# A paired selective scan whose two states both begin through a matmul into PSUM

## The edit

The scan's initial value is the constant zero in every chunk. The carried values are made for all 16 states of a tile in place of the 8 odd ones, and a second one-column matmul adds that of the first state to its own PSUM column.

```diff
--- before.py
+++ after.py
@@ -227,8 +227,8 @@
             s.zero_b = sb("zero_b", [128, 3 * NTB], BF16)
 
             s.d0_f = sb("d0_f", [128, 1], F32)
-            s.a0_f = sb("a0_f", [128, NP], F32)
-            s.carry = sb("carry", [128, 3, NP], BF16)
+            s.a0_f = sb("a0_f", [128, NST], F32)
+            s.carry = sb("carry", [128, 3, NST], BF16)
             s.x_b = sb("x_b", [128, 24, TL], BF16)
             s.du_b = sb("du_b", [128, TL], BF16)
             s.bc32 = sb("bc32", [32, TL], BF16)
@@ -600,10 +600,9 @@
         e.wait_ge(S["st_ev"], (j - NDT) * 2 + 2)
         if j - NDT >= 3:
             e.wait_ge(S["b_mm"], (j - 2) * NP)
-        e.tensor_tensor(
-            s.carry[:, j % 3, :], s.a0_f[:],
-            s.state[:, j % NDT, :].rearrange("p (q n) -> p q n", n=2)[
-                :, :, 1], ALU.mult).then_inc(S["carry"], 1)
+        e.tensor_tensor(s.carry[:, j % 3, :], s.a0_f[:],
+                        s.state[:, j % NDT, :], ALU.mult
+                        ).then_inc(S["carry"], 1)
 
     def gpsimd_cmul(s, e, k):
         S = s.sem
@@ -865,9 +864,10 @@
             if tb == 0 and c > 0:
                 if p == 0:
                     e.wait_ge(S["carry"], j - NDT + 1)
-                e.matmul(s.ps_b[:, k % 2, 1, 0:1], s.eye_b[:],
-                         s.carry[:, j % 3, p:p + 1], start=False, stop=True,
-                         skip_group_check=True)
+                for n in range(2):
+                    e.matmul(s.ps_b[:, k % 2, n, 0:1], s.eye_b[:],
+                             s.carry[:, j % 3, 2 * p + n:2 * p + n + 1],
+                             start=False, stop=True, skip_group_check=True)
         mm.then_inc(S["b_mm"], 1)
 
     def tensor_misc(s, e, k, c, st):
@@ -1167,8 +1167,7 @@
 
         S = s.sem
         n = j - NDT
-        a_odd = s.c_A[:, j % NDT * NST:(j % NDT + 1) * NST].rearrange(
-            "p (q n) -> p q n", n=2)[:, :, 1]
+        a_tile = s.c_A[:, j % NDT * NST:(j % NDT + 1) * NST]
         e.wait_ge(S["sp_ln"], j + 1)
         if n > 0:
             e.wait_ge(S["a0"], n)
@@ -1177,7 +1176,7 @@
         e.wait_ge(S["d0"], n + 1)
         if n > 0:
             e.wait_ge(S["carry"], n)
-        e.activation(s.a0_f[:], a_odd, AF.Exp, scale=s.d0_f[:, 0:1]
+        e.activation(s.a0_f[:], a_tile, AF.Exp, scale=s.d0_f[:, 0:1]
                      ).then_inc(S["a0"], 1)
 
     def scalar_state(s, e, j, half):
@@ -1517,7 +1516,6 @@
 
     def vector_scan(s, e, k):
         S = s.sem
-        c = k // STEPS
         j, p = divmod(k, NP)
         if p % 4 == 0 and j > 0:
             e.wait_ge(S["st_ev"], min(j - 1, NJ - NDT - 1) * 2 + p // 4 + 1)
@@ -1529,13 +1527,11 @@
         e.wait_ge(S["b_mm"], k + 1)
         if k == 0:
             e.wait_ge(S["zero_col"], 1)
-        n = 2 * p
-        init = s.state[:, j % NDT, n:n + 1] if c > 0 else 0.0
         e.tensor_tensor_scan(
             s.h[:, p, :, :].rearrange("p n t -> p (n t)"),
             s.dae_x[:, k % 3, :, :].rearrange("p n t -> p (n t)"),
             s.ps_b[:, k % 2, :, :].rearrange("p n t -> p (n t)"),
-            init, ALU.mult, ALU.add).then_inc(S["scan"], 1)
+            0.0, ALU.mult, ALU.add).then_inc(S["scan"], 1)
 
 
 _NC = None
```

## What the kernel has to compute

```python
delta = softplus(einsum('blr,dr->bld', delta_un, dt_proj_w) + dt_proj_b)
delta_a_exp = exp(einsum('bld,dn->bldn', delta, A))
delta_b_x = einsum('bld,bln,bld->bldn', delta, Bm, x)
def step(state, inp):
    dae, dbx, c = inp
    state = dae * state + dbx
    y = einsum('bdn,bn->bd', state, c)
    return (state, y)
```

## The kernel as it stood

| what | us |
|---|---|
| time, median of 3 runs | 1290.77 (1289.91 to 1291.6) |
| time of the profiled execution | 1286.83 |
| its span | 1285.3 |
| VectorE busy | 1190.1 (93%) |
| ScalarE busy | 989.8 (77%) |
| GpSimd busy | 958.3 (75%) |
| TensorE matmul busy | 940.7 (73%) |
| mean granted TensorE clock | 0.905 of full |

### One profiled run, no edit

How to read it: one execution, slowest core, us unless ns; L and a number is a source line. 1 busy time by engine, 2 the same in 40 slices (tenths; PEclk the granted TensorE clock), 3 DMA queues, 4 the chain that set the end, 5 groups by cost and what they waited for, 6 DMA issues and landing times.

```text
span 1285.3 us, 27617 instructions; the slowest of 8 cores (1274.0 to 1285.3 us)
## 1 busy us (share of the span) xinstructions
PE 940.7 (73%) x8529; PEld 578.0 (45%) x8529; DVE 1190.1 (93%) x615; ACT 989.8 (77%) x1711; POOL 958.3 (75%) x656
## 2 busy tenths in 40 slices
PE   3456666766688996766688997667589998878852
PEld 1344444444445554444454554444355554445421
DVE  1999999999999999999999899999999999999725
ACT  1576766777677899899777698899877798999544
POOL 1976776667986676788996567788997666799932
PEclk9588888888899999888799899888889999998976
DMA  7487788665669974243659875435549965465855
GB/s 109 91 130 142 132 112 152 104 119 97 128 91 201 170 144 83 50 117 79 164 84 169 181 145 91 54 89 120 128 92 165 171 141 104 95 152 147 161 108 157
DMA packets 336430, 159.62 MB, mean 124 GB/s; under 512 B 311216, under 2 KB 319632, under 8 KB 334496
## 3 DMA queue, kind: packets, MB, share of 16 engines
q1 hardware_dynamic: 325680, 133.32, 53.1%
q0 software_dynamic: 10608, 24.55, 11.5%
HBM read 83.29 MB, written 25.23 MB: 84 GB/s over the span
## 4 chain that ended last, share of the span: by engine, by line
DVE 28%; ACT 24%; issue 23%; SPq 8%; POOL 6%; PE 6%; DMA 4%; ACTq 1%; DVEq 0%; POOLq 0%
DVE h L1534 27%; ACT dae_x L1162 11%; ACT dae_x L1160 6%; SPq L485 4%; POOL r_b L722 2%; SPq L440 2%; POOL g L618 2%; PE pa L861 1%; DMA x_b<-xT 1%; PE pb L929 1%; DMA uT<-u_b 1%; ACT delta L1149 1%; SPq L413 1%; DMA w_sl<-wbf 1%; ACT r_b L1199 1%
## 5 line engine op out<-in xcount | busy, mean ns | idle before, releaser
L1534 DVE TENSOR_TENSOR_SCAN h<-dae_x,state,pa 128x1024 bf16<-128x1024 f32 x384 | 862.1, 2321 | 15.1 <-PE pa L861 11.9
L618 POOL TENSOR_TENSOR g<-h,C_rep 128x1024 bf16<-128x1024 bf16 x320 | 678.0, 2126 | 231.7 <-DVE h L1534 223.4
L861 PE MATMUL pa<-diagB,uT 128*128 128x128 bf16 x4096 | 357.0, 232 | 257.8 <-DVE h L1534 236.1
L1160 ACT ACTIVATE dae_x<-delta,c_A 128x512 f32<-128x512 bf16 x512 | 367.2, 717 | 203.0 <-DVE h L1534 202.4
L861 PEld LDWEIGHTS pa<-diagB,uT 128*128 128x128 bf16 x4096 | 272.8, 103 | 446.4 <-issue 433.2
L1162 ACT ACTIVATE dae_x<-delta,c_A 128x511 f32<-128x511 bf16 x512 | 361.8, 707 | 0.0
L1534 DVE TENSOR_TENSOR_SCAN h<-dae_x,pa 128x1024 bf16<-128x1024 f32 x128 | 281.1, 2263 | 4.9 <-PE pa L861 4.4
L929 PE MATMUL pb<-r_b,w_sl 128*128 128x512 bf16 x768 | 199.1, 381 | 8.5 <-DMA w_sl<-wbf 8.5
L821 PE MATMUL pb<-g,eye_b 128*128 128x512 bf16 x320 | 134.3, 420 | 15.1 <-ACT r_b L1199 11.5
L823 PE MATMUL pb<-g,eye_b 128*128 128x512 bf16 x320 | 133.3, 416 | 0.0
L840 PE MATMUL pb<-diagC,hT 128*128 128x128 bf16 x1536 | 132.0, 235 | 0.8 <-DMA hT<-h 0.8
(11 more groups left out here) (176 smaller groups left out, 783.3 us busy)
## 6 DMA issues: line engine op xcount, KB each, us to landing
w_sl<-wbf SPq DMA_DIRECT2D x64, 512.0 KB, 4.4
x_b<-xT POOLq DMA_DIRECT2D x16, 512.0 KB, 9.2
wbf<-wsw POOLq DMA_DIRECT2D x16, 512.0 KB, 6.3
out<-r_b SPq DMA_DIRECT2D x8, 1024.0 KB, 4.3
C_rep<-bcscr SPq DMA_DIRECT2D x20, 256.0 KB, 4.4
out<-r_b POOLq DMA_DIRECT2D x4, 1024.0 KB, 5.7
hT<-h SPq DMA_TRANSPOSE x192, 3.5
out<-diagB SPq DMA_DIRECT2D x4, 512.0 KB, 5.2
```

What stands on the lines that cost most here:

```text
L618: e.tensor_tensor(s.g[:, g % NG, :, :], s.h[:, p, :, :], s.C_rep[:, GP.index(p), :, :], ALU.mult).then_inc(S["cmul"], 1)
L861: mm = e.matmul(s.ps_b[:, k % 2, n, tb * 128:(tb + 1) * 128], s.uT[:, j % 3, tb, :], s.diagB[:, p, tb, n, :], start=True, stop=True, skip_ ...
L1160: e.activation(s.dae_x[:, k % 3, 0, :], s.delta[:, j % 3, :], AF.Exp, scale=s.c_A[:, n:n + 1])
L1534: e.tensor_tensor_scan(s.h[:, p, :, :].rearrange("p n t -> p (n t)"), s.dae_x[:, k % 3, :, :].rearrange("p n t -> p (n t)"), s.ps_b[:, k % ...
```

## Expected

VectorE was taken to bound the kernel where the change acts. Of 22 us saved on scans, 7 and 9 us were counted as kept, 16 us: 1290.8 less 16 gives about 1275 us, range 1267 to 1284.

## Timing with the edit

Faster: a run takes 1.3% less time than it did.

The changed kernel took 1272.62 us (median of 4 runs, 1271.53 to 1273.5) against 1290.34 us before: the ratio is 0.9872, with a 95% interval of 0.9855 to 0.9888. That is 17.7 us less; the prediction said 1275 us. The profiled execution took 1272.74 us, and the spans of its eight cores lie between 1259.5 and 1271.2 us, against 1274.0 to 1285.3 us before. In some executions the cores of one die show a lower granted clock and take longer; the times, spans and idle times given in this document leave such executions and such cores out.

A forecast was written before the change was run, and what follows sets the result against it.

The forecast's parts named there:

- The step that priced the operand: VectorE, chunks 2 to 4: each of 384 scans loses about 0.06 us with the constant initial value, 22 us in all.
- The step that priced the added matmul: TensorE: 384 added one-column matmuls; one more pair per step should occupy about 0.06 us.
- The step that split the loss: Half the gain, 7 us, stays in some 240 scans with TensorE or ScalarE nearly full; all, 9 us, in 144.
- The way to a slower kernel: TensorE becomes the limit over about 160 scans: some 13 us added, 9 given back, near 1295 us; chance of slower 0.05.

## Review

### Why the prediction was right: the scan's operand, and what the other engines took back

**The main cause.** VectorE bounds chunks 2 to 4, and a scan over 1024 elements that reads its initial value from a tile column takes 2321 ns, one with the constant zero 2263 ns. The change makes 384 scans of the second kind, and VectorE is busy 22.7 us less. The time fell by 17.7 us, from 1290.34 to 1272.62, where 1275 had been forecast. With the column put back alone, zeros in it and nothing that rewrites it, the scans took 2325 ns and the kernel 1268.5 us, where the same kernel with the constant took 1252.9 us and the kernel without the change 1265.7 us (all three with plain copies for the DMA transposes). So the price is that of the operand: not of a wait on the state, not of the moved tiles, not of the new order on TensorE.

**The step that priced the operand was right.** The prediction took 0.06 us for each of 384 scans, 22 us, from the difference of the two forms in the profile before. Back to back the changed kernel's 88 scans of chunk 4 take 2.18 us each, against 2.24 before.

**The step that priced the added matmul was right in its end.** It was said to take about 0.06 us of TensorE's time in each step, and the sum gave it no term of its own. With plain copies for the transposes, the kernel with the constant but without the second matmul took 1253.0 us, with it 1252.9 us. The way to a slower kernel, by a TensorE that becomes the limit, did not come about.

**The step that split the loss was mis-sized in both halves, and by luck the errors cancelled.** It kept half of the gain, 7 us, in some 240 scans where TensorE or ScalarE is nearly full, and all of it, 9 us, in the rest. Of the 240, some 160 were TensorE's, so about 5 us were to be lost to TensorE and about 2 to ScalarE. A stretch of 128 steps, from one chunk's row mean to the next, shows another split (means over the cores, for the stretches that begin in chunks 2 and 3):

| idle time before scans, us per stretch | first 80 or so scans | the rest |
|---|---|---|
| before, full kernel | 1.4 and 3.2 | 2.2 and 2.2 |
| changed, full kernel | 2.1 and 4.9 | 5.0 and 5.0 |
| before, plain copies for the DMA transposes | 0.0 and 0.0 | 2.2 and 2.3 |
| changed, plain copies | 0.0 and 0.0 | 5.1 and 5.2 |
| before, plain copies, ScalarE's row work cut to 256 of 2048 columns | 0.0 and 0.0 | 0.1 and 0.0 |
| changed, plain copies, ScalarE's row work cut | 0.0 and 0.0 | 1.5 and 1.5 |

- Where TensorE looked full (29.17 of 30 us of matmuls before) little or nothing was lost to it. In the changed kernel, in a window of 30 us there, TensorE shows 29.44 us and VectorE still 30.00; with plain copies the first 80 or so scans have no idle time at all. The 0.7 and 1.7 us by which it rose there in the full kernel are absent without the transposes; they differ from core to core, and whether the change causes them stays open. The Trainium skill, Perfetto Trace Analysis, section "Identifying the Most-Contended Engine", calls matmul busy time a poor measure, because matmuls are pipelined, and judges TensorE's headroom by the FLOPs it reaches and by the busy share of its weight loads. The trace agrees: in that window the weight loads are busy 17.26 of 30 us, and VectorE waits for nothing.
- In the last 46 or so scans of a stretch nothing was gained. Shorter scans save 46 times 0.06, 2.8 us, and the idle time there grew by 2.8 us.

**Who took it back.** In that part ScalarE has the decays of every step and the row work on the chunk before, and is busy up to 29.39 of 30 us. It delays VectorE in two ways, both in these rows of the changed kernel's timeline (start, duration, engine, instruction, idle before and its releaser):

```profile
538.47 2.08 ACT L1345 ACTIVATE r_b<-r_b,tok 128x2048 f32<-128x2048 f32 x1
...
541.07 0.70 ACT L1162 ACTIVATE dae_x<-delta,c_A 128x511 f32<-128x511 bf16 x1
...
541.68 0.57 ACT L1198 ACTIVATE r_b<-pb 128x512 bf16<-128x512 f32 x1
541.94 2.29 DVE L1530 TENSOR_TENSOR_SCAN h<-dae_x,pa 128x1024 bf16<-128x1024 f32 x1 [0.57 <-ACT dae_x L1162]
...
542.50 0.58 PE L820 MATMUL pb<-g,eye_b 128*128 128x512 bf16 x1 [2.10 <-ACT r_b L1198]
...
544.16 0.42 PE L860 MATMUL pa<-diagB,uT 128*128 128x128 bf16 x2
...
544.47 0.80 PE L860 MATMUL pa<-diagB,uT 128*128 128x128 bf16 x6
...
545.38 2.29 DVE L1530 TENSOR_TENSOR_SCAN h<-dae_x,pa 128x1024 bf16<-128x1024 f32 x1 [1.15 <-PE pa L860]
```

A normalization of 2.08 us stands ahead of the decay, which comes 0.57 us late for the scan. The copy that frees the output's PSUM (L1198) comes behind it too; TensorE waits 2.10 us for that copy; the next step's u*B (L860) stands behind the matmul that waited, and the scan waits 1.15 us "for TensorE". With ScalarE's row work cut, in the changed kernel with plain copies, TensorE's waits on that copy fell from 16.0 to 2.9 us (core 0), and every wait of this part but those at the chunk's border was gone.

The next limit is GpSimd. Around the border between two chunks it builds the next chunk's diagonal tiles and is busy 30.00 of 30 us. With ScalarE's row work cut, 1.5 us of idle time per stretch remain there, where the same cut without the change leaves 0.1 or less.

So of some 22.7 us saved on VectorE about 8 went to new idle time, 5.6 us of it in the last parts of the two stretches. How it divides is shown with plain copies: there the change adds 2.9 us to the last part of a stretch, and 1.4 us when ScalarE's row work is cut. The row work thus accounts for about half. That the other half is owed to GpSimd is read from the waits alone; no run relieved GpSimd.

### What to carry to other kernels

Compare an instruction's forms in the profile that is already there: two groups of one operation with the same shapes, one with a tile operand and one without, gave its price here before anything was changed (58 ns, and 62 ns when the operand alone was put back). An operand of one column is worth moving to another engine when the engine that reads it is the limit and the other has room in every step. Here the gain on the limiting engine was kept where the others wait for it, and lost where ScalarE or GpSimd was as full as VectorE; count that stretch by stretch, and follow a wait "for TensorE" to what TensorE itself waited for.

### What the runs showed of the hardware

- One bf16 column of initial values costs a scan over 1024 elements 58 ns on VectorE when the column is the carried state (2321 against 2263 ns), and 62 ns when it is a column that is not rewritten after the start (2325 against 2263 ns).
- Scans in a row come every 2.18 us for 1024 elements, 2.13 ns per element. The Trainium skill, DVE: opcode table, instruction layouts, handler registers and perf-mode slots, section "Datapath and trigger behaviour", says that the built-in scan runs at half throughput because it routes its result back to an earlier stage. At the 0.96 GHz that VectorE: DVE Perf Modes, section "Specifications", of the Trainium skill gives, two cycles per element are 2.08 ns, an estimate, or 2.13 us for 1024 elements; the trace agrees but for some 50 ns per scan.
- A second one-column matmul per step, 384 in all, moved the time by less than the interval of the runs (1252.9 us with it, 1253.0 without, both with plain copies for the transposes).
